# A recommendation tower on one core: embedding tables first in the load order, look-ups spread over two stages, copies moved within ScalarE's order

## What was changed

The last piece of the diff stands in TensorE's loop over F's matmuls, behind each group of four. Four things are moved; no work is added or taken away but for a few semaphore waits.

1. **Loads.** The four tables go from ACT's queue to SP's, between the ids and W2. `b1`, the small biases and dense go from SP's queue to ACT's, behind W1.
2. **Look-ups.** `p_over` and `p_rows` get four banks each, one for each tile, taken from the banks of W2's transposes. Before W2's transposes stand only the spreads and look-ups of tiles 0 and 1. The spreads of tiles 2 and 3 stand in F behind its eighth matmul, look-up 2 behind the twelfth, look-up 3 behind the sixteenth. VectorE's one-hots of tiles 2 and 3 stand between `two_high(21, 25)` and `two_high(19, 21)`, its `choose(2)` and `choose(3)` in front of `group(0, 2)`.
3. **z1 weights and dense.** ScalarE makes the z1 weights before W2's evictions, as soon as `S` is ready, and no more among tile 0's savings. Dense is transposed behind W2's transposes (bank `p_x`) and no more behind W's.
4. **A tile's copies.** ScalarE spreads all five groups of tile t in front of `save_z(t - 1)`.

```diff
             sp.dma_start(idx[:, :, :], ids.rearrange("(t p) f -> p t f", p=P)).then_inc(ids_in, 16)
+            for i, f in enumerate(LOOKUPS):
+                sp.dma_start(table[0:VP, i, :, :], tables[f].rearrange("(p g c) k -> p g (c k)", g=2, c=WAYS)
+                              ).then_inc(table_in, 16)
             sp.dma_start(region2[:, 0:HID * FIELDS], W2.rearrange("h i j -> h (i j)")).then_inc(w2_in, 16)
-            sp.dma_start(S[:, ONES:FW], b1.unsqueeze(1), allow_slow_non_contiguous=True).then_inc(b1_in, 16)
...
-            sp.dma_start(dense_rows[:, :, :], dense.rearrange("(t p) d -> p t d", p=P)).then_inc(dense_in, 16)
...
             act.dma_start(w1[:, :, :], W1).then_inc(w1_in, 16)
-            for i, f in enumerate(LOOKUPS):
...
+            act.dma_start(S[:, ONES:FW], b1.unsqueeze(1), allow_slow_non_contiguous=True).then_inc(b1_in, 16)
...
+            act.dma_start(dense_rows[:, :, :], dense.rearrange("(t p) d -> p t d", p=P)).then_inc(dense_in, 16)
...
+            act.wait_ge(wsym_zero, 1)
+            act.wait_ge(wsym_zero_pool, 1)
+            act.wait_ge(s_ready, 1)
+            for args in z1_copies:
+                pair_weights(*args)
...
+            last.then_inc(wsym_z1, 1)
             for i, (j0, j1) in enumerate(W2T):
...
                 save_second(0, k, nc.scalar.copy).then_inc(t_saved[1], 1)
-                for args in z1_copies[4 * k:4 * k + 4]:
-                    pair_weights(*args)
...
             for t in range(1, TILES):
-                spread(t, 0)
-                spread(t, 1)
+                for g in range(NG):
+                    spread(t, g)
                 save_z(t - 1)
                 save_h1(t - 1)
-                spread(t, 2)
                 save_h2(t - 1)
                 save_y(t - 1)
-                spread(t, 3)
-                spread(t, 4)
...
+                if i == 1:
+                    pe.wait_ge(w2t_saved, len(W2T))
+                    pe.wait_ge(dense_saved, 1)
+                    spread_over(2)
+                    spread_over(3)
+                if i in (2, 3):
+                    look_up(i)
```

More of the change, by code:

```diff
@@ L350, in save_y, with pair_weights @@
                 nc.scalar.copy(yrow[0:1, t, :, :], p_x[0:1, 0:P].rearrange("o (s q) -> o q s", q=QUADS)).then_inc(y_saved, 1)
+            def pair_weights(s, r, col, n):
+                return nc.scalar.copy(wsym[:, s, r:r + n], S[:, col:col + n])
+            z1_copies = (
+                [(Z1_ONE, AA0 + tri(b), FIELDS * b, b + 1) for b in range(CUT)]
+                + [(Z1_ONE, bb_row(f), BBS + (f - A) * (NB + 1), FIELDS - f) for f in range(A, FIELDS)]
+                + [(Z1_MIX + 1, MIX_ROWS[1] - MID + tri(b) - tri(CUT), FIELDS * b, b + 1) for b in range(CUT, A)])
+            act.wait_ge(wsym_zero, 1)
[3 more added lines that the diff above has]
+                pair_weights(*args)
+            for part in (0, 1):
+                c0, c1 = MIX[part]
+                last = nc.scalar.copy(
+                    wsym[:, Z1_MIX + part, 0:(c1 - c0) * A].rearrange("p (a c) -> p a c", c=c1 - c0),
+                    S[:, 0:BBS].rearrange("p (a c) -> p a c", c=FIELDS)[:, :, c0:c1])
+            last.then_inc(wsym_z1, 1)
             for i, (j0, j1) in enumerate(W2T):
@@ L356, in _ @@
                                p_w2[i % 4][:, 0:n * P].rearrange("p (j h) -> p j h", h=P)).then_inc(w2t_saved, 1)
+            act.wait_ge(dense_t, 1)
+            nc.scalar.copy(denseT[0:DENSE, :, :, :],
+                           p_x[0:DENSE, :].rearrange("d (t q s) -> d t s q", t=TILES, q=QUADS)).then_inc(dense_saved, 1)
             def base_weights(j):
@@ L724, in _ @@
                 last.then_inc(w2t_done, 1)
-            look_up(2)
-            look_up(3)
+            pe.wait_ge(dense_in, 16)
+            pe.wait_ge(w2t_saved, 4)
+            for t in range(TILES):
+                last = nc.tensor.matmul(p_x[0:DENSE, t * P:(t + 1) * P], dense_rows[:, t, :], ident[:, :],
+                                        start=True, stop=True)
+            last.then_inc(dense_t, 1)
             pe.wait_ge(s_ready, 1)
             pe.wait_ge(b1_in, 16)
-            pe.wait_ge(hot_ready, 2 * TILES)
+            pe.wait_ge(hot_ready, 2 * 2)
             for i, (j0, j1) in enumerate(W2T):
@@ L821, in _ @@
             pe.wait_ge(f_saved, FIELDS)
+            pe.wait_ge(rows_ready, TILES)
             turns(0)
@@ L832, in _ @@
                 last.then_inc(wt_done, 1)
-            pe.wait_ge(dense_in, 16)
-            for t in range(TILES):
-                last = nc.tensor.matmul(p_h1[0:DENSE, t * P:(t + 1) * P], dense_rows[:, t, :], ident[:, :],
-                                        start=True, stop=True)
-            last.then_inc(dense_t, 1)
             pe.wait_ge(wt_saved[0], -(-WT_BANKS // 2))
```

60 lines of the change are left out of this document (18 added, 42 removed).

## The computation

```
x1 = einsum('bik,bjk,hij->bhk', e, e, W1) + b1        # W1: 128 x 26 x 26
x2 = einsum('bik,bjk,hij->bhk', x1, e, W2) + b2       # W2: 128 x 128 x 26
z  = concat([x1, x2], axis=1).sum(axis=-1)            # 512 x 256
h  = relu(concat([z, dense]) @ W_top1 + b_top1)       # 272 -> 512
h  = relu(h @ W_top2 + b_top2)                        # 512 -> 256
y  = h @ W_top3                                       # 256 -> 1
```

## Where the time went without the edit

| what | us |
|---|---|
| median of three runs (188.3 to 190.47) | 189.47 |
| the profiled execution | 190.48 |
| its span, first to last instruction | 188.7 |
| TensorE busy (matmuls) | 152.9, 81% |
| VectorE busy | 103.2, 55% |
| ScalarE busy | 97.2, 51% |
| GpSimd busy | 96.3, 51% |
| chain that ended last, by engine | PE 65%, ACT 20%, DMA 7%, issue 6% |

### One profiled run, no edit

The page is one execution under the profiler, slowest core; times in us unless marked ns, Lnnn a source line. Parts: engine busy times, 40 slices in busy tenths (PEclk is TensorE's granted clock), DMA queues, the critical chain, the costliest instruction groups (busy, mean ns, idle before and its releaser), DMA issues.

```text
span 188.7 us, 3223 instructions
## 1 busy us (share of the span) xinstructions
PE 152.9 (81%) x1169; PEld 133.5 (71%) x1169; DVE 103.2 (55%) x328; ACT 97.2 (51%) x322; POOL 96.3 (51%) x97
## 2 busy tenths in 40 slices
PE   0207999999929985899839999938999983999995
PEld 0107994343329974599639999928999963999993
DVE  5810969499998602698004679801569930355001
ACT  3900246999975995571672346483345365242021
POOL 5887777788788777787777778740000000000000
PEclk9999999999975999999996999997999996699999
DMA  6885000100100001010000011000001000000100
GB/s 178 307 185 154 13 17 16 16 12 7 12 12 3 17 14 36 14 20 11 14 17 11 14 21 32 10 10 3 0 0 28 2 2 0 3 0 0 28 0 0
DMA packets 8118, 5.86 MB, mean 31 GB/s; under 512 B 4241, under 2 KB 7573, under 8 KB 7974
## 3 DMA queue, kind: packets, MB, share of 16 engines
q1 hardware_dynamic: 4622, 3.35, 6.7%
q0 software_dynamic: 2816, 1.45, 5.0%
q10 hardware_dynamic: 664, 0.86, 1.5%
HBM read 5.18 MB, written 0.00 MB: 27 GB/s over the span
## 4 chain that ended last, share of the span: by engine, by line
PE 65%; ACT 20%; DMA 7%; issue 6%; ACTq 1%; DVE 0%
PE p_t L746 16%; PE p_z L767 16%; PE p_t L754 9%; DMA region<-in_tbl 7%; ACT region L377 5%; ACT e_diag L308 4%; PE p_t L704 3%; PE p_x L807 2%; PE p_h L795 2%; PE p_h L704 2%; PE p_z L807 2%; PE p_t L738 2%; ACT region L394 1%; PE p_x L767 1%; PE p_h L774 1%
## 5 line engine op out<-in xcount | busy, mean ns | idle before, releaser
L271 POOL DMA_INDIRECT rows<-in_tbl,idx x88 | 93.8, 1066 | 27.9 <-issue 26.5
L662 DVE COPY L<-p_t 74x208 f32<-74x208 f32 x24 | 8.9, 371 | 41.9 <-PE p_t L754 41.9
L316 ACT COPY region<-p_t 124x352 f32<-124x352 f32 x32 | 14.4, 450 | 29.9 <-PE p_t L746 29.9
L767 PE MATMUL p_z<-region 124*128 124x128 f32 x256 | 29.6, 277 | 0.0
L767 PEld LDWEIGHTS p_z<-region 124*128 124x128 f32 x256 | 28.9, 192 | 0.5
L746 PE MATMUL p_t<-e_diag,pairs 128*124 128x108 f32 x128 | 20.0, 308 | 6.7 <-ACT e_diag L308 3.7
L746 PE MATMUL p_t<-region 128*124 128x108 f32 x128 | 19.9, 307 | 6.0 <-issue 6.0
L746 PEld LDWEIGHTS p_t<-e_diag,pairs 128*124 128x124 f32 x128 | 18.1, 219 | 7.8 <-issue 7.8
L746 PEld LDWEIGHTS p_t<-region 128*124 128x124 f32 x128 | 17.9, 217 | 6.5 <-issue 6.5
L565 DVE TENSOR_TENSOR pairs<-eT 128x32 f32<-128x32 f32 (+13 forms) x52 | 16.9, 392 | 0.3
L565 DVE TENSOR_TENSOR region<-eT 128x32 f32<-128x32 f32 (+13 forms) x52 | 16.8, 390 | 0.3
(11 more groups left out here) (113 smaller groups left out, 243.9 us busy)
## 6 DMA issues: line engine op xcount, KB each, us to landing
region<-in_L_rec_W SPq DMA_DIRECT2D x1, 1664.0 KB, 8.9
rows<-in_tbl,idx POOLq DMA_INDIRECT x88, 2.4
wt<-in_W_top SPq DMA_DIRECT2D x2, 512.0 KB, 5.1
region<-in_tbl ACTq DMA_DIRECT2D x4, 125.0 KB
w<-in_L_rec_W ACTq DMA_DIRECT2D x1, 338.0 KB, 3.4
gmix<-L SPq DMA_DIRECT2D x4, 56.0 KB
gmix<-L SPq DMA_DIRECT2D x4, 30.0 KB
gmix<-L SPq DMA_DIRECT2D x4, 28.0 KB
```

The source lines that it names most:

```text
L271: pool.indirect_dma_start(rows[:, t, f * EMB:(f + 1) * EMB], None, tables[f], bass.IndirectOffsetOnAxis(ap=idx[:, t, f:f + 1], axis=0),).t ...
L316: nc.scalar.copy(T[0:ROWS0, t % 2, 0:LONG, cols].rearrange("p s (b q) -> p s b q", q=QUADS), sums[0:ROWS0, 0:LONG, :, :])
L662: nc.vector.tensor_copy(L[0:ROWS1, :, cols].rearrange("p s (b q) -> p s b q", q=QUADS), sums[0:ROWS1, A - CUT:SINGLES1, :, :])
L767: last = nc.tensor.matmul(out, w, x, start=(n == 0), stop=(n == len(terms) - 1))
```

## Timing with the edit

New time over old: 0.9498, so faster.

The changed kernel takes 179.94 us (median of four runs, 178.66 to 181.05); the kernel before, run beside it, 189.97. The ratio is 0.9498 with a 95% interval of 0.9385 to 0.961: faster, by about 10 us. Each ratio leaves out runs more than 1.5% above the fastest of their kernel, while medians and ranges are of all runs. The profiled execution took 179.25, of which 177.4 are its span. The forecast was 179.4 with a range of 175 to 184.5.

The account below looks back on a forecast made before the run. The chain of work ending last, with four seams along TensorE's work, was taken to bound the kernel. Gains 4.3 + 2.2 + 2.0 - 0.8 + 2.4 = 10.1 us, from 189.47 to 179.4; range 175.0 to 184.5.

Parts of the forecast that it names:

- Tables: Look-up tables' DMA, now ahead of W2: lands at 10.9 instead of 15.1, bounds about 6 and 15.1.
- the small packets: Loads on the other queue during the tables: some 110 packets per engine, 11.5 ns each beside 45 ns per table row.
- The rival by which the tables come no earlier: Start of the kernel: tables held to 15.1, F starts at 25.2, total 183.7; chance 0.12.
- the one by bytes alone, at 6: Start of the kernel: tables land at 6, ScalarE's z1 copies bind, F at 19.2, total 177.7; chance 0.10.
- W2: W2's load behind the tables: landed by 16.4, TensorE reaches its transposes at 17.0, so covered by 0.6 us.
- ScalarE's queue: ScalarE before W2's evictions: DMA issues done at about 6.65, z1 copies at 16.2, first eviction covered by 1.2 us.
- The F stage: F starts at 20.9 for 28.55 and takes 26.6 us for 23.3; tile 0's pair matmuls begin 4.3 earlier.
- z1's weights: Tile 0's pair matmul turns: without the z1 copies TensorE paces them, gain 2.2 us, bounds 1.6 and 2.5.
- Dense and tile 1's copies: Tile 1's pair matmuls start 2.0 us earlier: dense some 1.1 of it, copies placed before z the rest.
- Tiles 2 and 3, and the clock: Later tiles: stall moves ahead of h1, costing 0.4 each; slow spells return 5.4 and cost 1.5 each, net 2.4.
- nothing given back: Rival on the clock: slow spells come whole in tiles 2 and 3, 3.4 us each, total 183.2; chance 0.17.
- F at half speed: Rival at F's start: transposes in front of it bring about 2 us of slow spell, total 181.4; chance 0.05.

Follow-up runs that it names:

- waits filled: Changed kernel with TensorE kept busy in four of its waits by 19, 16 and twice 14 identity matmuls: 173.49 us, ratio 0.9104.
- the third order: Changed kernel with ScalarE's next-tile copy groups 0, 1, 2 before z, 3 between z and h1, 4 between h1 and h2: 170.53 us.
- the longer fillers: Changed kernel with TensorE kept busy in four of its waits by 28, 30 and twice 27 identity matmuls: 182.43 us, ratio 0.9629.

## Review

### Why the prediction was right, point by point

**Tables.** Forecast 10.9, measured 11.73, within the bounds of 6 and 15.1. That the place in the order decides, and the number of engines, is shown by three runs: old queues 15.21, sixteen engines 8.66, no small loads beside the tables 10.01. The step that was off is the small packets. The forecast let each row and one small packet take 56.5 ns on five engines from 4.0 on, which is 177 rows from 4 to 6 us; 91 packets passed, on five engines that were less than half busy with them. So the loss is not the 11.5 ns of each packet, and what it is stays open; taking the small loads away brought 1.7 us for the 1.2 of that term. The rival by which the tables come no earlier falls with the first of these runs, and the one by bytes alone, at 6, isn't reached even with sixteen engines. The 0.8 us that came later was given back by look-ups of 3.42 + 1.79 for the 3.8 + 2.3 of the forecast, so F's start, 20.9, came out to a tenth by two errors that cancel.

**W2.** Forecast landed by 16.4 with 0.6 to spare. In the changed kernel, where TensorE reached its transposes at 16.94, TensorE did not wait for it; where TensorE was kept busy and came earlier, it had to, until 16.40. Right. In that run the cover is gone, so faster look-ups alone bring nothing more there.

**ScalarE's queue.** Forecast free at 6.65 and a cover of 1.2 us; measured 4.2 and 4.31. The step that failed is the price of an issue: I took SyncE's whole stretch for the six, with its 2.32 for the last, where ScalarE's took 0.45 to 0.53 each. It cost nothing, since ScalarE was not on the path.

**The F stage.** 20.9 to 47.4 is 26.5 us (forecast 26.6), and the copies behind it 3.73 (3.7). ScalarE's stalls did go.

**z1's weights.** Forecast 2.2, the copies' own effect 2.7 by the trace of the run that undoes them, 1.6 by its time. The stage gained 3.7, the other 1.0 by the slow spell that was shorter.

**Dense and tile 1's copies.** The 2.0 together came (1.9), but its split failed: I gave 1.1 of it to dense. From W's transposes to tile 1's turns it is 24.95 before, 24.15 with dense early and the old order of the copies, 23.1 with the new order and dense late, 23.04 with both. So the new order brings all of it by itself, and dense early, worth 0.8 beside the old order, brings nothing more beside the new one and costs 1.0 ahead of F. The false step is the sentence that dense frees some 1.1 in tile 1: by the same working z waits for the copies of tile 1, which don't move with dense. The sum stays right, since it has the two as one term and dense's 0.99 in the start of F.

**Tiles 2 and 3, and the clock.** I forecast 0.4 + 1.5 lost in each, for a wait of the same length ahead of h1, and 5.4 returned. The waits are 3.28 and 3.22; the slow spells cost 2.5 and 1.3, so 3.8 for 3.0. The 0.4 is borne out: with its waits filled a period is 29.4 us, and before it was 30.65 with a slow spell of 1.6 in it. This and tile 0's turns are the two places where a stage is off by about 1 us, and they have opposite signs. The rivals on the clock (nothing given back, F at half speed) did not come: tile 3's turns and their end gained 2.4, and F's first four matmuls took 1.90 for 1.71.

So the total was right by a mechanism that the runs bear out in its large terms (the loads' order 3.5 by time, z1's weights 2.7 and the copies' order 1.9 by the traces), and close to a few tenths only by luck, because errors of about 1 us cancelled. One part was not tried by itself, the look-ups' move into F: from the first look-up to F 4.2 us were gained and inside F 3.2 lost, with dense and the look-ups' clock in the first number. What the forecast had not seen is that the change left nearly as much as it took: the waits ahead of h1 and the slow spells behind them were worth 9.4 us by the medians of the third order, and it had priced the waits at nothing to win and the spells at 3.0 lost.

### What to carry to other kernels

When copies for the next stage and evictions for this one share an engine, place each copy where the other engine has work to cover it, one by one; moving them all ahead or all behind only moves the wait. Look at the partition count of a load that is on the path: 125 rows went by five DMA engines, and cutting off 13 of them took 3 us off its landing; small loads issued on the other queue beside it cost it 1.7. And price a wait of TensorE with the slow spell that follows it; keeping TensorE busy through the wait took the spells away where the waits stayed anyway, as long as the extra work ended with the wait; twice as much of it lost 2.5 us.

### What was not expected of the hardware

- A DMA issue from ScalarE took 0.45 to 0.53 us, while SyncE's queue showed 2.32 for one of the same loads. What SyncE's row waited for is not shown.
- Look-ups at half speed (3.42 us for 16 matmuls that take 1.79) stand in a window whose granted clock reads 1.00, so in this stretch the durations have to be read, not that column:

```profile
11.73:15.15 3.42, 3.42 (x18) 3.42 (x19) 0.00 (x0) 1.39 (x13) 2.51 (x4) 1.00 0.64 197
```

- Slow spells are not the same from run to run with the same waits: the head of tile 1, behind 3.28 us of waiting in the changed kernel and 3.29 with dense late, ran at 0.50 in one profile and at full speed in the other, and the changed kernel's four runs have mean granted clocks of 0.943 to 0.971. That this makes their spread of 2.4 us is not shown: with the waits filled four runs lie within 0.8 us, but with the longer fillers, at 0.99 to 1.00, within 2.5.
- Small loads on ScalarE's queue held up the tables' rows on SyncE's while the five DMA engines that carry them were less than half busy: 91 packets from 4 to 6 us, and 255 without the small loads.
